# State space scan: four of a batch's 24 input products formed on GpSimd from input rows broadcast through DRAM

### What does this kernel compute?

```python
lam = jax.nn.softplus(log_lambda)                                   # (192, 16)
delta = jax.nn.softplus(jnp.einsum('bld,ed->ble', x, Wd) + bd)
Ct = jnp.einsum('bld,nd->bln', x, WC)
A_d = jnp.exp(-delta[..., None] * lam)
B_d = delta[..., None] * Bt[:, :, None, :]
def step(h, inp):
    a, b, c = inp
    h = a * h + b
    y = h * c[:, None, :]
    return (h, y)
h0 = jnp.zeros((B, D, N), dtype=x.dtype)
xs = (jnp.swapaxes(A_d, 0, 1), jnp.swapaxes(B_d, 0, 1), jnp.swapaxes(Ct, 0, 1))
_, ys = jax.lax.scan(step, h0, xs)
flat = jnp.swapaxes(ys, 0, 1).reshape(B, L, D * N)
out = jnp.einsum('blk,dk->bld', flat, Wout) + bout
return out
...
h = h + _L0_attn_ref(_layernorm(h, axis=-1), ...)
```

### Which lines change?

In tiles 5, 8, 11 and 14 of each batch the product of delta and the B row is formed by GpSimd instead of VectorE, from a B row in fp32 that went to DRAM and came back broadcast to all 128 partitions. TensorE makes no spread for those tiles, and the scan reads the product from SBUF instead of PSUM. GpSimd forms it three tiles ahead, into one of two buffers, right after its C product. ScalarE's copy out of PSUM now takes the B rows along with the C rows and comes before the bf16 copy instead of after it, and ScalarE issues one more DMA of 16 rows per half. The SyncE queue issues one more broadcast of 4 rows to 128 partitions per batch.

```diff
--- before.py
+++ after.py
@@ -303,7 +303,7 @@
 CREDIT = 64
 
 
-def ssm(nc, h0, loglam, wd, bd, wb, wc, wout, bout, ct_d, h1):
+def ssm(nc, h0, loglam, wd, bd, wb, wc, wout, bout, ct_d, bt_d, h1):
 
 
 
@@ -322,6 +322,14 @@
     HB_AT = {14: 0, 17: 1, 20: 2}
     SUM_AT = {3: 0, 5: 1, 7: 2}
     OUT_AT = 4
+    BY_POOL, AHEAD = (5, 8, 11, 14), 3
+    NP_ = len(BY_POOL)
+    NSP = NU - NP_
+
+    def spreads(u):
+
+        return u + 1 - sum(1 for x in BY_POOL if x <= u)
+
     with ExitStack() as ctx:
         sb = lambda name, shape, dt=F32: ctx.enter_context(nc.sbuf_tensor("b_" + name, shape, dt))
         ps = lambda name, shape: ctx.enter_context(nc.psum_tensor("b_" + name, shape, F32))
@@ -348,6 +356,7 @@
         br, b2 = sb("br", [96, H0W]), sb("b2", [96, H0W], BF16)
         cs = sb("cs", [128, 2, S])
         cb = sb("cb", [128, 3, GU, S])
+        bb, bmul = sb("bb", [128, NP_, S]), sb("bmul", [128, 2, S])
         ae, hs, ys = (sb(n, [128, RING, S]) for n in ("ae", "hs", "ys"))
         pB = ps("pB", [128, 2, 1024])
         pF = ps("pF", [128, 512])
@@ -358,8 +367,9 @@
         s_h = [sem(f"s_h{k}") for k in range(2)]
         s_cb = [sem(f"s_cb{k}") for k in range(3)]
         s_ct = [sem(f"s_ct{k}") for k in range(2)]
+        s_bb = sem("s_bb")
         s_out = [sem(f"s_out{k}") for k in range(2)]
-        names = ("xn", "front", "faR", "b1", "bR", "b2", "bs", "ln", "delta", "B", "bm", "ae", "hs", "ys",
+        names = ("xn", "front", "faR", "b1", "bR", "b2", "bs", "ln", "delta", "B", "bm", "pm", "ae", "hs", "ys",
                  "wo", "ev", "fin", "hb")
         s = {n: sem("q_" + n) for n in names}
         s_aa = sem("s_aa")
@@ -394,7 +404,7 @@
                 sp.dma_start(h[:, k, :, :], rows(h0, k)).then_inc(s_h[k], 16)
 
             def body(b, i, k, first, last, load):
-                sp.wait_ge(s_ct[k], i * 32 + 32)
+                sp.wait_ge(s_ct[k], i * 64 + 64)
                 for g in range(NG):
                     n_dma = 16 if g * GU < NS else 32
                     sp.wait_ge(s["ys"], at(b, NU, (g - 2) * GU))
@@ -408,6 +418,11 @@
                             src = ct_d[b, 2 * j:2 * j + 2 * GU, :].rearrange("(n t) l -> t n l", t=2)
                             sp.dma_start(cb[64 * t:64 * t + 64, g % 3, :, :],
                                          src[t:t + 1].broadcast_to([64, GU, S])).then_inc(s_cb[g % 3], 16)
+                    if g == 0:
+                        sp.wait_ge(s["pm"], at(b, NP_, 0))
+                        rows_b = bt_d[b, BY_POOL[0]:BY_POOL[-1] + 1:BY_POOL[1] - BY_POOL[0], :]
+                        sp.dma_start(bb[:, :, :], rows_b.rearrange("(a n) l -> a n l", a=1)
+                                     .broadcast_to([128, NP_, S])).then_inc(s_bb, 16)
                     if g == 3 and not first:
                         store(b - 1, 1 - k)
                     if g == NG - 1 and load:
@@ -438,7 +453,7 @@
 
         @block.gpsimd
         def _(pool):
-            for n in ("ys", "hb", "delta", "fin"):
+            for n in ("ys", "hb", "delta", "fin", "pm"):
                 pool.sem_inc(s[n], CREDIT)
             pool.memset(ident[:, :], 0.0).then_inc(s_id0, 1)
             pool.memset(sel[:, :, :], 0.0).then_inc(s_id0, 1)
@@ -481,6 +496,15 @@
                 out = ho[:, k, 2 * c:2 * c + n, :]
                 pool.tensor_tensor(out, out, hb[:, k, 2 * c:2 * c + n, :], ALU.add).then_inc(s["fin"], 1)
 
+            def weigh_pool(b, k, n):
+                if n == 0:
+                    pool.wait_ge(s_bb, b * 16 + 16)
+                if n < 2:
+                    pool.wait_ge(s["hs"], at(b, NU, BY_POOL[n - 2] + 1 - NU))
+                else:
+                    pool.wait_ge(s["hs"], at(b, NU, BY_POOL[n - 2] + 1))
+                pool.tensor_tensor(bmul[:, n % 2, :], delta[:, k, 0, :], bb[:, n, :], ALU.mult).then_inc(s["pm"], 1)
+
             def body(b, i, k, first, last):
                 for u in range(NU):
                     g = u // GU
@@ -490,6 +514,8 @@
                     pool.wait_ge(s["wo"], at(b, NU, u + 1 - RING))
                     pool.tensor_tensor(ys[:, u % RING, :], hs[:, u % RING, :], cb[:, g % 3, u % GU, :],
                                        ALU.mult).then_inc(s["ys"], 1)
+                    if u + AHEAD in BY_POOL:
+                        weigh_pool(b, k, BY_POOL.index(u + AHEAD))
                     if u in SUM_AT and not first:
                         residual(b - 1, i - 1 + k, 1 - k, SUM_AT[u])
                     if not last and 3 <= FRONT_AT.get(u - DVE_LAG, FS) < 7:
@@ -543,12 +569,11 @@
                 half = step - 7
                 lo, hi = HALF[half]
                 if half == 0:
-                    a_eng.wait_ge(s["B"], at(b, NU, -NU))
+                    a_eng.wait_ge(s["B"], at(b, NSP, -NSP))
+                    a_eng.wait_ge(s_ct[k], i * 64)
+                a_eng.activation(cs[0:96 + NS, k, lo:hi], pF[0:96 + NS, 0:hi - lo], ACT.Copy)\
+                    .then_inc(s["faR"], 1)
                 a_eng.activation(bs[:, k, lo:hi], pF[0:96, 0:hi - lo], ACT.Copy).then_inc(s["b1"], 1)
-                if half == 0:
-                    a_eng.wait_ge(s_ct[k], i * 32)
-                a_eng.activation(cs[96:96 + NS, k, lo:hi], pF[96:96 + NS, 0:hi - lo], ACT.Copy)\
-                    .then_inc(s["faR"], 1)
 
         def front_act_late(b, i, k, step):
             if step >= 7:
@@ -560,6 +585,7 @@
                 a_eng.activation(b2[64:96, 0:hi - lo], br[64:96, 0:hi - lo], ACT.Copy).then_inc(s["b2"], 1)
                 a_eng.wait_ge(s["faR"], at(b, FS, step + 1))
                 a_eng.dma_start(ct_d[b, :, lo:hi], cs[96:96 + NS, k, lo:hi]).then_inc(s_ct[k], 16)
+                a_eng.dma_start(bt_d[b, :, lo:hi], cs[0:NS, k, lo:hi]).then_inc(s_ct[k], 16)
 
         def front_ln_act(b, i, k):
 
@@ -676,6 +702,8 @@
 
             def spread(b, k, u):
 
+                if u in BY_POOL:
+                    return
                 if u == 0:
                     pe.wait_ge(s["bs"], at(b, 2, 2))
                 pe.wait_ge(s["hs"], at(b, NU, u + 1 - 2))
@@ -763,17 +791,22 @@
 
                 if u == 0:
                     dve.wait_ge(s["delta"], at(b, 4, 4))
-                dve.wait_ge(s["B"], at(b, NU, u + 1))
+                dve.wait_ge(s["B"], at(b, NSP, spreads(u)))
                 v.tensor_tensor(pB[:, u % 2, OFF:OFF + S], delta[:, k, 0 if u < NS else 1, :], pB[:, u % 2, OFF:OFF + S],
                                 ALU.mult).then_inc(s["bm"], 1)
 
             def body(b, i, k, first, last):
                 for u in range(NU):
-                    weigh(b, k, u)
+                    if u in BY_POOL:
+                        dve.wait_ge(s["pm"], at(b, NP_, BY_POOL.index(u) + 1))
+                        product = bmul[:, BY_POOL.index(u) % 2, :]
+                    else:
+                        weigh(b, k, u)
+                        dve.wait_ge(s["bm"], at(b, NSP, spreads(u)))
+                        product = pB[:, u % 2, OFF:OFF + S]
                     dve.wait_ge(s["ae"], at(b, NU, u + 1))
-                    dve.wait_ge(s["bm"], at(b, NU, u + 1))
                     dve.wait_ge(s["ys"], at(b, NU, u + 1 - RING))
-                    v.tensor_tensor_scan(hs[:, u % RING, :], ae[:, u % RING, :], pB[:, u % 2, OFF:OFF + S], 0.0,
+                    v.tensor_tensor_scan(hs[:, u % RING, :], ae[:, u % RING, :], product, 0.0,
                                          ALU.mult, ALU.add).then_inc(s["hs"], 1)
                     if not last:
                         if u - DVE_LAG - 1 in FRONT_AT:
@@ -2942,7 +2975,8 @@
     h0 = dram("h0", (T, DS))
     h1, h2, h3 = (dram(f"h{n}", (T, D)) for n in range(1, 4))
     token_selection(nc, x, tok_gamma, tok_beta, tok_w, tok_b, dram("score", (NB, N_IN)), h0)
-    ssm(nc, h0, ssm_lam, ssm_wd, ssm_bd, ssm_wb, ssm_wc, ssm_wout, ssm_bout, dram("ct", (NB, 16, S)), h1)
+    ssm(nc, h0, ssm_lam, ssm_wd, ssm_bd, ssm_wb, ssm_wc, ssm_wout, ssm_bout, dram("ct", (NB, 16, S)),
+        dram("bt", (NB, 16, S)), h1)
     dense_experts(nc, h1, gate_w, gate_b, gate_bias, wu, bu, wg, bg, wd, bd, swu, sbu, swg, sbg, swd, sbd,
                   dram("wt", (T // (4 * TP), 17, 4 * TP)), h2)
     scratch = {
```

### Where does the old version spend its time?

The page is one execution under the profiler, slowest core; times in us unless marked ns, Lnnn a source line. Parts: engine busy times, 40 slices in busy tenths (PEclk is TensorE's granted clock), DMA queues, the critical chain, the costliest instruction groups (busy, mean ns, idle before and its releaser), DMA issues. The chain is left out here.

```text
span 4843.2 us, 75411 instructions
## 1 busy us (share of the span) xinstructions
PE 3765.6 (78%) x23732; PEld 2846.5 (59%) x23732; DVE 3528.1 (73%) x6651; ACT 2607.0 (54%) x5078; POOL 1768.2 (37%) x2215
## 2 busy tenths in 40 slices
PE   0059999995899999999907778888788853559998
PEld 0049999994799999999904421111122223459998
DVE  6849888986666666666477669999677755856665
ACT  4535555553344444444334579999788842433332
POOL 4647777773244444433300012222100012433333
PEclk9999999997899999999955655555555555579999
DMA  3235555444222222222233590000111145443332
GB/s 96 84 90 149 140 135 147 138 134 117 78 78 78 78 78 78 78 78 76 75 112 91 169 343 30 22 22 23 63 67 67 66 133 143 126 123 95 116 117 69
DMA packets 285815, 484.45 MB, mean 100 GB/s; under 512 B 47214, under 2 KB 217134, under 8 KB 272594
## 3 DMA queue, kind: packets, MB, share of 16 engines
q1 hardware_dynamic: 264082, 455.22, 30.4%
q0 software_dynamic: 20480, 25.87, 1.8%
q10 hardware_dynamic: 1024, 0.54, 0.0%
HBM read 354.05 MB, written 136.51 MB: 101 GB/s over the span
## 5 line engine op out<-in xcount | busy, mean ns | idle before, releaser
L976 POOL TENSOR_TENSOR c_ap<-c_ac,c_ap 128x420 fp32r<-128x420 f32 x340 | 428.6, 1261 | 733.9 <-ACT c_ap L1121 733.5
L693 PE MATMUL b_pA<-b_woutT,b_ys 128*105 128x192 f32 x3840 | 689.4, 326 | 1.3 <-ACT b_ho L579 0.4
L693 PEld LDWEIGHTS b_pA<-b_woutT,b_ys 128*105 128x105 f32 x3840 | 610.5, 171 | 12.1 <-ACT b_ho L579 3.9
L491 POOL TENSOR_TENSOR b_ys<-b_hs,b_cb 128x525 f32<-128x525 f32 x384 | 507.4, 1322 | 221.1 <-DVE b_hs L776 178.2
L1953 DVE TENSOR_REDUCE g_raw<-g_pS 128x1 f32<-128x525 f32 x816 | 549.5, 703 | 31.0 <-PE g_pS L1908 29.7
L1929 ACT ACTIVATE g_pS<-g_pS,g_stt 128x525 f32<-128x525 f32 x816 | 553.7, 776 | 19.3 <-POOL g_stt L1882 18.5
L1908 PE MATMUL g_pS<-g_qk 16*128 16x262 bf16 (+1 forms) x1536 | 461.4, 408 | 93.2 <-ACT g_pS L1929 35.7
L776 DVE TENSOR_TENSOR_SCAN b_hs<-b_ae,b_pB 128x525 f32<-128x525 f32 x384 | 479.1, 1248 | 39.8 <-ACT b_ae L606 5.1
L1121 ACT ACTIVATE c_ap<-c_ac 128x420 fp32r<-128x420 f32 x340 | 189.2, 557 | 589.9 <-DVE c_ac L1253 588.2
L1246 DVE SCALAR_TENSOR_TENSOR c_pG<-c_pG,c_bc,c_su 128x420 f32<-128x420 f32 x340 | 225.5, 663 | 325.1 <-ACT c_su L1118 316.8
L1041 PE MATMUL c_pD<-cw_wd,c_ap 128*105 128x192 f32 x4080 | 438.6, 257 | 18.6 <-POOL c_ap L976 18.6
(11 more groups left out here) (385 smaller groups left out, 8366.6 us busy)
## 6 DMA issues: line engine op xcount, KB each, us to landing
b_cb<-dram_ct SPq DMA_DIRECT2D x64, 1050.0 KB
c_wb<-dram_wt SPq DMA_DIRECT2D x60, 840.0 KB, 10.5
b_cb<-dram_ct SPq DMA_DIRECT2D x64, 525.0 KB
dram_slots<-k_empty SPq DMA_DIRECT2D x16, 1544.0 KB
c_wb<-dram_wt SPq DMA_DIRECT2D x20, 1050.0 KB
o_xr<-dram_slots SPq DMA_DIRECT2D x64, 258.0 KB
dram_qk<-f_qk SPq DMA_DIRECT2D x16, 787.5 KB
g_qk<-dram_qk SPq DMA_DIRECT2D x16, 787.5 KB
```

Source lines behind the costliest of these rows:

```text
L491: pool.tensor_tensor(ys[:, u % RING, :], hs[:, u % RING, :], cb[:, g % 3, u % GU, :], ALU.mult).then_inc(s["ys"], 1)
L693: ins = pe.matmul(into, ys[:, u % RING, t * TP:(t + 1) * TP], woutT[:, u % NU, :], start=(u == 0 and t % 2 == 0), stop=(u % NU == NU - 1), ...
L976: nc.gpsimd.tensor_tensor(ap[LO][:, r, :], ac[:, r, :], ap[HI][:, r, :].bitcast(F32), ALU.subtract)\
```

### How long did it take before?

| what | value |
|---|---|
| time, median of 3 runs | 4838.54 us (4837.43 to 4840.34) |
| the profiled execution's own time | 4844.94 us |
| its span in the trace | 4843.2 us |
| PE, DVE, ACT, POOL busy over the whole span | 78%, 73%, 54%, 37% |
| first scan starts, last scan starts | 320.1 us, 1147.4 us |
| scans in the stage | 384 (24 in each of 16 batches) |

### What did the forecast say?

The prediction took TensorE to bound the scan stage where front work is mixed in, VectorE elsewhere. Savings of spreads and products, less ScalarE's added wait, were taken as 1.1 us a batch, 16 x 1.1 = 18 us: 4821 us, range 4806 to 4836.

### What happened to the run time?

The edit cost 0.66% of the run time.

The change made the kernel slower: 4871.9 us (median of 4 runs, 4867.6 to 4876.0) against 4839.4 us for the kernel before beside it. The ratio is 1.0066, 95% interval 1.0049 to 1.0084, some 32 us. The forecast was 4821 us, in a range of 4806 to 4836. (The B rows of the diff are `Bt = einsum('bld,nd->bln', x, WB)` of the reference.)

A forecast was written before the change was run, and what follows sets the result against it.

The forecast's parts named there:

- TensorE is the tighter engine where front work is mixed in: Scan stage: TensorE, busy 817 of 828 us, limits beside the next batch's front steps; elsewhere VectorE's pair sets 1.94 us.
- Four products of 0.69 us leave VectorE: Per batch VectorE loses four products, 2.8 us; only tile 5 may gain up to 0.69 us from that.
- The nearest risk that the text named: GpSimd falls behind, scans at tiles 8, 11, 14 wait, or its products slow: about 4852 us; chance of slower 0.11.
- GpSimd takes four products of about 1.32 us and keeps up: GpSimd gets 5.3 us a batch on top of 38, in a period of 51.7, with three tiles of lead.
- ScalarE's copy before the bf16 copy costs little, most of it in slack: ScalarE's earlier C and B row copy adds up to 0.85 us a batch to VectorE's wait, mostly in slack.
- Four left-out spreads are worth 0.34 us each on TensorE, 1.4 us: Per batch TensorE drops four spreads, 0.34 us each by the distance 718.16 to 718.50, 1.4 us in all.
- Net 1.1 us a batch, 18 us: Scan stage: net saving of 1.1 us in each of 16 batches, 18 us, giving 4821 us.

### Why was the prediction wrong?

**The cause.** The kernel became slower by 0.66% because the change moved one input of 64 scans from PSUM to SBUF. Such a scan reads both inputs from SBUF, and so do GpSimd's products and sums, the product of each scan's result with its C row (the C product) above all; the two engines then take turns by nearly whole instructions. The scans took 2450 ns on average instead of 1248, 77 us more on VectorE, against 44 us of products taken off it. Where the place of that input was undone (ScalarE copied the product into PSUM, with GpSimd's products and the added transfers kept), the kernel took 4839.2 us, a ratio of 0.9998 to the kernel before, against 1.0066. Where only that place was changed in the kernel before, the ratio was 1.0028, and with GpSimd's four products left out of the changed kernel it was 1.0038, most of it in tiles without such scans: the place of the input and GpSimd's added work make the full loss only together.

The Trainium skill, in SBUF — State Buffer, section "Who interferes with whom", states that a VectorE instruction with two SBUF inputs contends with a GpSimd instruction that reads SBUF, and that the loser is blocked fully rather than slowed. The trace agrees: a scan that starts 0.6 us into a C product of 1.30 us takes 1.80, one that starts with GpSimd idle 1.23. It shows more than one lost turn too: of two C products of some 1.3 us each that ran back to back until 501.91 us, the second started after the scan's recorded start at 499.81, and the scan ended only at 503.03. In the changed kernel 32 of 64 scans took over 2.6 us.

Point by point:

- *TensorE is the tighter engine where front work is mixed in.* Right for the kernel before with a delay: the scans of tiles 4 to 10 still kept VectorE's pace of 1.94 us, and TensorE's backlog showed from tile 11 on, with every second distance at 2.60 to 2.66 us. The change ended it: TensorE's waits for a scan rose from 39 us (29.3 and 9.7) to 115 (79.2 and 36.2) in the stage. The sum was done with the old limit.
- *Four products of 0.69 us leave VectorE.* Right: 264.6 us became 220.4. The step that failed stands beside it: the scan was carried over at 1248 ns although its operand moved. No term of the sum priced it. The nearest risk that the text named was that GpSimd comes late or that GpSimd's products slow down beside VectorE's, at about 4852 us; that VectorE's scans are the ones held, and 77 us of it, stood nowhere.
- *GpSimd takes four products of about 1.32 us and keeps up.* Their size was 1.21 us, and VectorE waited for them only 7 us in all. But the backlog they make is what lengthened the collision: with the products left out and the scans still reading SBUF, the scans fell to 1.65 us and the kernel to 4858.9 us. That GpSimd was only 74% busy before (615 of 828 us) said nothing on when its operations run.
- *ScalarE's copy before the bf16 copy costs little, most of it in slack.* Its size was right (0.39 us against 0.43 assumed), its place wasn't: where ScalarE copied GpSimd's product to PSUM early, so that no scan collided, VectorE's wait at tile 17 was 1.24 us instead of 0.89 and that tile took 0.35 us more; the tiles 15 to 23 together took 0.45 us a batch more.
- *Four left-out spreads are worth 0.34 us each on TensorE, 1.4 us.* A little too much. The 0.34 us is the distance of a spread behind a front step; behind a projection it is 0.27 or 0.28 us, so four are nearer to 1.2 us (an estimate from the two distances):

```profile
720.08 0.26 PEld L683 LDWEIGHTS b_pB<-b_bs,b_sel 96*128 96x128 bf16 x2
720.35 1.59 PEld L693 LDWEIGHTS b_pA<-b_woutT,b_ys 128*105 128x105 f32 x10
```

- *Net 1.1 us a batch, 18 us.* With the collision taken away by ScalarE's copy, placed early, and VectorE's waits in the old order, tiles 0 to 14 of a batch were 1.0 us shorter, against the 1.4 us of the four left-out spreads; 0.45 us was lost again in the tiles 15 to 23. The kernel came to 4836.5 us, a ratio of 0.9987, so in the run nearest to a change without the collision the gain was a third of the forecast. That run carries an extra copy of 0.6 us and a wait of 22 us for it, which the forecast didn't have. Of the 51 us between forecast and result some 38 went with the collision (1.0066 to 0.9987); how the other 13 divide wasn't separated.
- *The kernel before showed the hint.* In its trace the one VectorE operation with two SBUF inputs is put down at 728.03, and the C product beside it took 1.54 us instead of the usual 1.30 (the longest of its 384 was 1549 ns):

```profile
728.03 0.43 DVE L731 TENSOR_TENSOR b_bs<-b_br,b_b 32x263 bf16<-32x263 f32 x1
```

```profile
728.08 1.54 POOL L491 TENSOR_TENSOR b_ys<-b_hs,b_cb 128x525 f32<-128x525 f32 x1 [0.65 <-DVE b_hs L776]
```

The order of VectorE's waits was suspected as a second cause and, beside the collision, isn't one. Put back in the changed kernel it took 17 us off VectorE's idle time and left the kernel at 4872.7 us; moved in the kernel before it gave 0.9986. Whether it costs time once the collision is gone was not tried by itself.

### What carries over to other kernels?

When work is moved from VectorE to GpSimd, ask first where every operand of the VectorE instructions that stay will lie: here one that had a PSUM input and then had two in SBUF took turns with GpSimd, and the work moved to GpSimd made those turns longer. Price the instruction that reads the moved result, not only the one that was moved; the min/median/max of an instruction, with a short minimum and a long median, shows such turns at once (1224, 2578 and 3543 ns here). Where an engine is held by another's instructions, time saved ahead of the collision can be given back in it, as 17 us of VectorE's idle time were here, so judge such a saving only once the collision is gone.

### What did the runs show of the hardware that was not expected?

- A scan that starts while GpSimd runs one of several queued operations can be held for two of them: 499.81 to 503.03 us, 3.22 us, beside two C products of 1.3 us each. Half of the scans from SBUF in the changed kernel took over 2.6 us.
- In the changed kernel the shortest scan with both inputs in SBUF took 1224 ns, the shortest with one of them in PSUM 1246.
- In the kernel before, waiting for the product first and for the decay factor second made the start of the scan come 0.73 us after the product's start instead of 0.78, and the kernel 0.14% faster (0.9986, 0.9977 to 0.9996), with nothing else changed.
